# Twelve-layer decoder on one core: another order of the side work in the two layers of turned attention

### What does this kernel compute?

```python
def _L1_attn_ref(x, Wc_down, Wq_up, Wkv_up, Wc_proj):        # "causal" below
    latent = x @ Wc_down
    q = (latent @ Wq_up).reshape(Bsz, Tlen, N_HEAD, HEAD_DIM)
    k, v = split(latent @ Wkv_up)                            # one k and v for all heads
    att = where(causal, einsum('bthd,bsd->bhts', q, k) * scale, -inf)
    y = einsum('bhts,bsd->bthd', softmax(att), v)
    return y @ Wc_proj

def _L1_xattn_ref(query, keys, values, mask, Wq, bq, Wk, bk, Wv, bv, Wo, bo):   # "cross" below
    q, k, v = query @ Wq.T + bq, keys @ Wk.T + bk, values @ Wv.T + bv
    energy = where(mask == 0, -1e20, einsum('bqhd,bkhd->bhqk', q, k))
    out = einsum('bhqk,bkhd->bqhd', softmax(energy / sqrt(HEAD_DIM)), v)
    return out @ Wo.T + bo

x = x + _L1_attn_ref(_layernorm(x), ...)
x = x + _L1_xattn_ref(_layernorm(x), ctx_1024, ctx_1024, mask, ...)
```

### What does the change do?

TensorE's steps for the next group move half a tile or a whole tile later (the layernorm's turn from the first place at u=0 to the last at u=0, the latent from u=0 to u=1, and so on), and the output projection from the end of u=2 to the end of u=3. VectorE's side work moves from behind divide(b-2) to between reduce(b) and the copy of the turned maximum(b), one kind of it in each tile of a group. ScalarE's copies of the projections follow TensorE's steps.

```diff
+        TURN_H, LATENT, QUERIES, KEYS, VALUES, PROJECT = 1, 2, 3, 4, 5, 7
 ...
 # TensorE, turn_h(j)
                     pe.wait_ge(normed, j + 1)
                     if j >= 3:
                         pe.wait_ge(added, j - 2)
+                    elif j >= 1:
+                        pe.wait_ge(v_ready, j)
 ...
 # TensorE, prepare(j, step)
-                        if step == 0:
+                        if step == TURN_H:
                             turn_h(j)
-                        if step == 1 and latent:
+                        if step == LATENT and latent:
                             latent_down(j)
-                        if step == 2:
+                        if step == QUERIES:
                             queries(j)
-                        if step == 3:
+                        if step == KEYS:
                             keys(j)
-                        if step == 4:
+                        if step == VALUES:
                             value_rows(j)
 ...
                     if b < NB:
                         prepare(i + 1, 2 * u + 1)
-                        if u == 2 and i >= 1:
+                        if 2 * u + 1 == PROJECT and i >= 1:
                             project(i - 1)
 ...
 # VectorE
                     if b < NB:
                         reduce(b)
+                        if u == 0 and i >= 2:
+                            add_output(i - 2)
+                        if u == 1 and i + 2 < NG:
+                            norm_stats(i + 2)
+                        if u == 2 and i + 2 < NG:
+                            norm_apply(i + 2)
+                        if u == 3 and i + 1 < NG:
+                            copy_values(i + 1)
                         copy_top(b)
+                    if b == NB:
+                        add_output(NG - 2)
                     if b >= 2:
                         divide(b - 2)
-                    if b >= NB:
-                        continue
-                    if u == 2 and i + 1 < NG:
-                        copy_values(i + 1)
-                    if u == 3 and i >= 1:
-                        add_output(i - 1)
-                    if i + 2 < NG:
-                        if u == 1:
-                            norm_stats(i + 2)
-                        if u == 2:
-                            norm_apply(i + 2)
                 add_output(NG - 1)
```

More of the change, by code:

```diff
@@ L676, in prepare @@
                     if j < NG:
-                        if step == 0:
+                        if step == TURN_H:
                             turn_h(j)
-                        if step == 1 and latent:
+                        if step == LATENT and latent:
                             latent_down(j)
-                        if step == 2:
+                        if step == QUERIES:
                             queries(j)
-                        if step == 3:
+                        if step == KEYS:
                             keys(j)
-                        if step == 4:
+                        if step == VALUES:
                             value_rows(j)
-                for step in range(5):
+                for step in range(2 * GROUP):
                     prepare(0, step)
@@ L747, in exponentials @@
                             .then_inc(expd, 1)
-                for step in range(4):
+                for step in range(2 * GROUP):
                     copy_prepared(0, step)
```

### Where does the old version spend its time?

The page is one execution under the profiler, slowest core; times in us unless marked ns, Lnnn a source line. Parts: engine busy times, 40 slices in busy tenths (PEclk is TensorE's granted clock), DMA queues, the critical chain, the costliest instruction groups (busy, mean ns, idle before and its releaser), DMA issues. The chain is left out here.

```text
span 3353.8 us, 53186 instructions
## 1 busy us (share of the span) xinstructions
PE 2526.7 (75%) x20516; PEld 1467.6 (44%) x20516; DVE 2096.9 (63%) x4141; ACT 1392.8 (42%) x2771; POOL 607.7 (18%) x581
## 2 busy tenths in 40 slices
PE   5777779999699899978869996788879934334361
PEld 3444546666344344434434444455544622222251
DVE  6888845555687555455545444687752228999657
ACT  5555547776222222222324432378712313444311
POOL 1333421111000233333410000111140030000003
PEclk8888879999799899988979998799979976677665
DMA  1000010000000000010000000200020110000010
GB/s 57 1 2 2 1 35 8 7 7 1 4 1 1 31 2 2 1 46 8 8 4 1 0 1 18 86 8 8 5 69 10 40 40 2 1 0 1 25 53 25
DMA packets 41989, 51.90 MB, mean 15 GB/s; under 512 B 9291, under 2 KB 30869, under 8 KB 40725
## 3 DMA queue, kind: packets, MB, share of 16 engines
q1 hardware_dynamic: 39700, 44.39, 4.2%
q0 software_dynamic: 2048, 4.20, 0.4%
HBM read 39.39 MB, written 9.18 MB: 14 GB/s over the span
## 5 line engine op out<-in xcount | busy, mean ns | idle before, releaser
L130 POOL TENSOR_TENSOR l_rstd<-l_moments,const_minus_half 128x4 f32<-128x4 f32 x104 | 118.6, 1141 | 1570.8 <-DVE l_moments L124 1544.3
L1419 PE MATMUL l_p_gate<-l_h_t,w_wg 128*128 128x512 f32 x400 | 208.4, 603 | 0.0
L1442 PE MATMUL l_p_out<-l_hidden,w_wd 128*128 128x512 f32 x400 | 204.4, 594 | 3.0 <-DVE l_hidden L1712 2.9
L2922 DVE SCALAR_TENSOR_TENSOR l_mix<-l_decay,l_cb 128x1024 f32<-128x1024 f32 x128 | 169.2, 1336 | 45.3 <-ACT l_decay L2805 42.8
L796 DVE TENSOR_REDUCE l_top<-l_ring 128x8 f32<-128x1024 f32 x128 | 150.7, 1220 | 68.0 <-PE l_ring L630 67.6
L2805 ACT ACTIVATE l_decay<-l_p_ring 128x1024 f32<-128x1024 f32 x128 | 130.2, 1031 | 148.2 <-PE l_p_ring L2695 146.8
L348 ACT ACTIVATE l_probs<-l_probs,l_minus_top 128x128 f32<-128x128 f32 x512 | 156.8, 393 | 55.8 <-DVE l_minus_top L407 55.7
L1712 DVE TENSOR_TENSOR l_hidden<-l_act_out,l_p_spread 128x512 f32<-128x512 f32 x128 | 85.7, 685 | 128.9 <-ACT l_act_out L1540 128.7
L3182 PE MATMUL l_p_s<-const_ident,l_z 128*128 128x128 f32 x128 | 29.2, 423 | 179.4 <-ACT l_z L3221 179.4
L1202 DVE TENSOR_REDUCE l_minus_top<-l_p_score 128x4 f32<-128x1024 f32 x64 | 78.2, 1224 | 106.3 <-PE l_p_score L1030 102.5
L136 DVE TENSOR_SCALAR l_h<-x_res,l_moments,l_rstd 128x128 f32<-128x128 f32 (+1 forms) x384 | 112.4, 355 | 44.3 <-POOL l_rstd L130 44.0
(11 more groups left out here) (472 smaller groups left out, 6287.7 us busy)
## 6 DMA issues: line engine op xcount, KB each, us to landing
l_c_t<-in_ctx_t SPq DMA_DIRECT2D x24, 256.0 KB, 2.8
l_rows_in<-l_zero SPq DMA_DIRECT2D x1, 2432.0 KB
l_tile_h<-l_rows_in SPq DMA_DIRECT2D x38, 64.0 KB, 1.9
l_rows_out<-l_tile_y SPq DMA_DIRECT2D x38, 64.0 KB, 1.5
w_mask<-in_mask SPq DMA_DIRECT2D x1, 2048.0 KB, 9.2
w_wg<-in_l2f_wg SPq DMA_DIRECT2D x1, 2048.0 KB
w_wu<-in_l2f_wu SPq DMA_DIRECT2D x1, 2048.0 KB
w_wd<-in_l2f_wd SPq DMA_DIRECT2D x1, 2048.0 KB
```

Of the source, the lines that this page charges most:

```text
L130: return nc.gpsimd.tensor_tensor(rstd[:, :], moments[:, :, 1], minus_half[:, 0:moments.shape[1]], ALU.pow)
L1419: nc.tensor.matmul(p_gate[k % 2][:, :], w["wg"][:, s, :], h_t[:, g % 4, :], start=True, stop=True)\
L1442: nc.tensor.matmul(p_out[:, :], w["wd"][:, s, :], hidden[:, k % 4, :], start=(s == 0), stop=(gated and s == steps - 1)).then_inc(down, 1)
L2922: nc.vector.scalar_tensor_tensor(mix[:, g % RING, :, :], decay[:, g % RING, :, :], 1.0, bcast(cb[:, i % 2, n // 4, :], [T, QH, T], 1), ALU ...
```

### What were the times without the change?

| what | before |
|---|---|
| time, median of 3 runs | 3348.7 us (3342.15 to 3352.09) |
| the profiled execution's own time | 3355.69 us |
| its span, granted TensorE clock | 3353.8 us, 0.859 |
| causal layer, 1138 to 1420 us of the span | TensorE busy 261.85 of 282 us, granted clock 0.99; VectorE busy 141.98 |
| cross layer, 1460 to 1712 us | TensorE busy 218.07 of 252 us, granted clock 0.91; VectorE busy 152.13 |
| reduce (L796), each half | 1220 ns, 128 in the two layers |
| side work of VectorE, mean of one | L821 678 to 692 ns; L817 679 ns; L790 679 ns; L776 958 ns; L784 276 ns, four a group; L136 388 ns, four a group; L118 278 ns, four a group |
| one group, by the starts of like reduces | causal 1252.38 to 1289.61 us; cross 1513.64 to 1547.55 us |

### What was expected?

TensorE was taken to bound both layers, so only its waits could be won. Causal about 10 us plus cross about 27, less 3 at the layer ends, net 34 us: 3315 us, range 3300 to 3335.

### Faster or slower?

Run time went down by 1.6%.

| what | before | after |
|---|---|---|
| time, median of 4 runs each | 3345.43 us (3337.83 to 3352.09) | 3291.94 us (3286.37 to 3297.17) |
| ratio, 95% interval | | 0.9842 [0.9817, 0.9867] |
| span of the profiled execution, granted TensorE clock | 3353.8 us, 0.859 | 3287.2 us, 0.863 |

The account below looks back on a forecast made before the run.

Parts of the forecast that it names:

- That TensorE bounds both layers: Both layers: TensorE sets the time, in the causal one busy 261.85 of 282 us, so only its waits can be won.
- That the wait of the projection goes: Output projection's wait for the copy of the values, 12.6 us causal and 19.4 us cross, is removed.
- That the slow clock goes with it: Cross layer, behind the wait: projection, scores and values regain 0.9, 0.9 and 0.7 us, 6 x 2.5 us.
- That the side work costs nothing in the gap: VectorE's wait for the turned maximum, 1.31 us in cross: longest piece, about 2 us, overhangs some 0.7, counted as nothing.
- That the cross layer gives back 1.2 us a group: Cross layer: new waits for the maximum's first half, about 0.4 us in about three tiles a group, 6 x 1.2 lost.
- That the ends of the layers cost 3 us: End of each layer: one more serial projection and add, some 1.5 us each, 3 us back.
- Causal: 10 forecast: Causal layer: 12.6 us of projection wait less 6 x 0.4 for new maximum waits, about 10 us gained.
- Cross: 27 forecast: Cross layer: 19.4 us of wait plus 6 x 2.5 for the clock, less 6 x 1.2, about 27 us gained.
- The way to slower: New short waits lower TensorE's clock: 2.5 us in two tiles of 14 groups, 70 us, 3385 us; chance of slower 0.05.

### Why was the prediction right in its mechanism and too small in its size?

**The main cause.** The kernel became faster because TensorE no longer waits for one bank of PSUM. Before, VectorE copied the projected values out of that bank only behind its divide, and the output projection, which writes the same bank, stood idle: 12.6 us over 6 times in the causal layer, 19.4 us over 6 times in the cross layer. After the 3.24 us waits of the cross layer TensorE also ran for some 6 us at 1.2 instead of 2.4 GHz (granted clock 0.51 in that window). With the copy in a gap where VectorE had nothing to do, both are gone. Put back behind the divide, the copy alone (without its mask row) took the kernel from 3291.94 to 3329.15 us, 37 of the 53 us gained (in the trace 37.5 of the 48.9 us of the two layers). Moving VectorE's side work alone, with every step of TensorE where it was, gave 3282.03 us, the whole gain. (The kernel before took 3345.43 us beside the first of these times and 3341.57 us beside the two others.) The Trainium skill, "PSUM — Partial Sum Buffer", section "PSUM bank collisions raise a hardware error", says that two engines must not touch one bank in the same partitions at the same time, and that the hardware does not arbitrate it, so the program has to order them. That the order costs a wait is what the trace of the kernel before shows: a copy ends at 1543.03 us, and the projection behind it starts at 1543.18 us.

**That TensorE bounds both layers: right.** Layernorm work put back behind the divide, some 29 us of VectorE, cost 2.6 us in the trace and nothing that the timed runs show (3285.1 us).

**That the wait of the projection goes: right,** in all 12 places. The margin is not the whole tile that the prediction gave it, though: copy and projection are in the same tile, and in the cross layer the copy ends 1.1 us before the projection starts.

**That the slow clock goes with it: right, and the size too.** The forecast took 2.5 us in each of 6 groups, 15 us. Three idle matmuls in the place of the wait, six times, kept the clock at 1.00 and made the kernel before 14 us faster (ratio 0.9952 [0.9936, 0.9967]), though the projection came hardly earlier. The Trainium skill, "TensorE: Matmul & The Clock Gate", "Part 1: The HAM clock gate", says that "the default state is throttled, and activity releases the throttle", and that the level follows how busy TensorE has been of late; by that rule the trace agrees, for idle matmuls did as well as real ones.

**That the side work costs nothing in the gap: right, for a reason that the forecast did not have.** It took the longest piece, the cross layer's mask row and copy of the values, as 2 us in a gap of 1.31 and let TensorE cover the rest. In its new place the piece takes 1.2 us and leaves 0.19 us of the gap, for the mask row takes 0.42 us there instead of 1.03: it no longer runs beside GpSimd. Where two pieces shared a gap (the variant with TensorE's old steps) the projection still did not wait.

**That the cross layer gives back 1.2 us a group: this is the step that failed.** The size of the new waits for the maximum was right: 0.43 us in three tiles of a group, 1.29 us. What was wrong is that they were taken off in full, as if TensorE had lost nothing else in the old order. The old order had lost 0.51 us to the maximum, 0.24 us to the add of the output and 0.16 us to the divide in a group, 0.91 us together, since VectorE came late there. That goes too, and the forecast put it at nothing. TensorE's waits for the first half of the maximum went from 7.5 to 10.4 us over the cross layer, 2.9 us more and not 7.2. A steady group of the cross layer went from 34.02 to 27.97 us, 6.05 us less, where the forecast had 4.5. Of those 6.05 the wait makes 3.24, the clock about 2.65 (0.97 on the projection, 0.20 on the masks, 0.90 on the scores, 0.57 on the values), the old small waits 0.91, less 1.29 for the new ones. The other 0.5 us or so lies mostly in pieces of idle time too short for the view to name them: in one tile of such a group before, the matmuls behind the sums started 1.18 us after them and the values 1.18 us after the scores, where it is 1.01 and 0.95 us in the kernel after.

**That the ends of the layers cost 3 us: wrong, they cost nothing.** From the last reduce of the causal layer to the first of the cross layer it is 40.64 us before and after, and the first add of the output behind the cross layer's last reduce starts 5.48 us after it in both.

**The sum.** Causal: 10 forecast, 11.0 measured. Cross: 27 forecast, 37.9 measured; the 1.5 us a group of the failed step are about 9 of the 11 us between them. Ends: 3 us back forecast, 0 measured. In all 34 against 48.9 us in the trace and 53 us in the timed runs, whose interval, 44 to 61 us, holds the 48.9.

**The way to slower did not come.** The new waits of a steady group, 0.43 us each, left the granted clock at 1.00 over 136 us.

**What the change does beside its main part is slightly the wrong way.** TensorE's steps half a tile later gain nothing: with the old steps and VectorE's new order the two layers took 518.2 us instead of 523.9 us in the trace. That fits fewer waits for the first half of the maximum (8.8 us instead of 18.0), but the timed runs of the two kernels do not tell them apart.

### What carries over to other kernels?

When a matmul waits for a copy out of its bank, look at what the copying engine does just before: if it sits behind other work while the same engine idles earlier in the tile, moving the copy there can cost nothing, as here. Price a TensorE wait by the wait and by the durations of the matmuls behind it, against the same lines elsewhere in the trace; here, in the cross layer, the second part was nearly as large as the first (2.65 us behind a wait of 3.24). When a new order brings small waits, take from them the small waits that the old order already had in the same places.

### What did the runs show of the hardware?

Waits of the same length did not always bring TensorE's clock down. All six of 3.24 us did in the cross layer; with the copy put back without its mask row, five of six waits of 2.29 us did; and of the causal layer's six waits of 2.1 us in the kernel before, one did (one and two of six in two other kernels that have the same wait), where the timeline has

```profile
1381.67 2.04 PE L611 MATMUL l_p_misc<-w_wo,l_heads_t 128*128 128x128 f32 x8 [2.10 <-DVE l_v_own L790]
1383.51 1.76 PE L625 MATMUL l_ring<-l_causal_b,l_ident_b 128*128 128x512 bf16 x4
```

and the same two lines, 37 us earlier, have

```profile
1344.45 1.13 PE L611 MATMUL l_p_misc<-w_wo,l_heads_t 128*128 128x128 f32 x8 [2.09 <-DVE l_v_own L790]
1345.42 1.03 PE L625 MATMUL l_ring<-l_causal_b,l_ident_b 128*128 128x512 bf16 x4
```

So a wait near 2 us has a price that varies from one place and one execution to the next, by 1.6 us a tile here (13.03 against 11.42 us). Keeping TensorE busy with useless matmuls where it would have waited cost nothing here and kept the clock.

An instruction of VectorE can take longer beside GpSimd. The mask row (128x512, int32 to bf16) took 1.03 us in each of the 14 places where an instruction of GpSimd ran during it, in the kernel before and in the one with idle matmuls, and 0.41 to 0.43 us in the 34 places of all six profiled executions where none did. So 0.6 us of each 3.24 us wait was most likely this, though no run moved GpSimd's work alone.
